# A wait-and-memset before two centrings, single-pass leaf biases, and an attention output computed in two token halves

## The diff under test

Four things. (1) In two of the four norms of a layer (attention norm of half 1, FFN norm of half 0) DVE issues, after the moments are complete, a one-column memset and waits for its end before it subtracts the mean. (2) The attention output of a half is computed in two parts of 256 tokens, in banks 0 and 1; the bias rows of the second part are written between the two parts; each part has its own gelu and addition, with two bn_stats each. (3) The value bias is added in the product K * value and the sign comes from the reduction, so that the small operation that added and negated goes. (4) The leaf biases are kept as fp32r in two parts on 32 rows, high and low, against a one-hot selection that has each leaf twice, so that their products are fp32r; the selection is written once, as fp32r, instead of as bf16 and then copied.

```diff
+            def centred_after_root(l, h, n):
+                dve.wait_ge(S_["var"], norm_count(l, h, n) + 2)
+                own.link(V.memset(after_stats[:, :], 0.0))
+                return centre(h, norm_count(l, h, n) + 2)
...
-            def products(l, h):
+            def products(l, h, s):
...
-                done = own.mark(V.tensor_tensor(z(h, 9), z(h, 8), ps[h][:, 1, :], ALU.mult))
+                done = own.mark(V.scalar_tensor_tensor(z(h, 9), ps[h][:, 1, :], col(V_BV, s), z(h, 8), ALU.add, ALU.mult))
...
-                return own.mark(V.tensor_reduce(kv, by_batch(z(h, 9)), AX_X, ALU.add))
+                return own.mark(V.tensor_reduce(kv, by_batch(z(h, 9)), AX_X, ALU.add, negate=True))
...
-                own.link(V.tensor_scalar(mean, mean, col(V_BV, s), -1.0, ALU.add, ALU.mult))
...
             def sums(l, h, n):
 
                 dve.wait_ge(S_["f_ft"], back_count(l, h, n))
-                dve.wait_ge(S_[("f_og", "f_w2g")[n]], l * 2 + (h + 1))
-                add_residual(h, ps[h][:, 3, :], z(h, 4 + n))
-                stats(h)
+                if n == 1:
+                    dve.wait_ge(S_["f_w2g"], l * 2 + (h + 1))
+                    add_residual(h, ps[h][:, 3, :], z(h, 5))
+                    stats(h)
+                    return
+                for part in range(2):
+                    dve.wait_ge(S_["f_og"], l * 4 + (2 * h + part + 1))
+                    at = token_part(part)
+                    own.link(V.tensor_tensor(yt[:, h].rearrange("p i d -> p (i d)")[:, at], ps[h][:, 3, at], z(h, 4)[:, at],
+                                             ALU.add))
+                    for i in range(part * (TILES // 2), (part + 1) * (TILES // 2)):
+                        own.step(V.bn_stats(stat[:, h, i, 0:6], yt[:, h, i, :]))
...
             def layer(l, s, first=False, final=False):
...
-                scale(l, 1, 0, centred_rows(l, 1, 0))
+                scale(l, 1, 0, centred_after_root(l, 1, 0))
                 sums(l, 0, 1)
                 moments(0, own.n)
-                scale(l, 0, 1, centred_rows(l, 0, 1))
+                scale(l, 0, 1, centred_after_root(l, 0, 1))
...
             def gelu_o(l, h):
-                act.wait_ge(S_["f_o"], l * 2 + (h + 1))
-                nc.scalar.activation(z(h, 4), ps[h][:, 0, :], ACT.Gelu_apprx_tanh).then_inc(S_["f_og"], 1)
+                for part in range(2):
+                    act.wait_ge(S_["f_o"], l * 4 + (2 * h + part + 1))
+                    nc.scalar.activation(z(h, 4)[:, token_part(part)], ps[h][:, part, token_part(part)], ACT.Gelu_apprx_tanh
+                                         ).then_inc(S_["f_og"], 1)
...
             def biases(l, h, s):
 
                 pe.wait_ge(S_["f_den"], l * 2 + (h + 1))
-                bias_rows(h, 0, 0, s)
+                bias_rows(h, 0, 0, s, range(TILES // 2))
                 bias_rows(h, 2, 1, s)
 
             def attn_out(l, h, s):
                 pe.wait_ge(S_["f_u"], l * 2 + (h + 1))
-                for i in range(TILES):
-                    ins = T.matmul(ps[h][:, 0, tok(h, i)], z(h, 12)[:, tok(h, i)], wl[s][:, 3 * D:4 * D], start=False,
-                                   stop=(i == TILES - 1))
-                ins.then_inc(S_["f_o"], 1)
+                for part in range(2):
+                    tiles = range(part * (TILES // 2), (part + 1) * (TILES // 2))
+                    if part == 1:
+                        bias_rows(h, 1, 0, s, tiles)
+                    for i in tiles:
+                        ins = T.matmul(ps[h][:, part, tok(h, i)], z(h, 12)[:, tok(h, i)], wl[s][:, 3 * D:4 * D], start=False,
+                                       stop=(i == tiles[-1]))
+                    ins.then_inc(S_["f_o"], 1)
...
-                keep_warm(8, ps[1][:, 0, :])
+                keep_warm(7, ps[1][:, 0, :])
                 attn_out(l, 0, s)
...
                 turns_back(1)
+                pe.wait_ge(S_["f_og"], l * 4 + 2)
                 keep_warm(4, ps[0][:, 1, :])
                 turns(l, 0, 0)
...
+            own.link(V.tensor_copy(leaf_rows[:, :], leaf_b2[:, :]))
+            V.scalar_tensor_tensor(leaf_rows[:, :], leaf_rows[:, :], kc[0:TREES * QUAD, K_LOW:K_LOW + 1], leaf_b2[:, :],
+                                   ALU.mult, ALU.add).then_inc(S_["p_hot"], 1)
...
-                V.tensor_scalar(selb[:, h], ps[h][0:TREES * QUAD, 2, :], kc[0:TREES * QUAD, K_GOAL:K_GOAL + 1], None,
-                                ALU.is_equal).then_inc(S_["h_stb"], 1)
-            for h in HALVES:
-                dve.wait_ge(S_["h_stb"], h + 1)
-                V.tensor_copy(selt[:, h], selb[:, h]).then_inc(S_["h_stc"], 1)
+                V.tensor_scalar(selt[:, h], ps[h][0:TREES * QUAD, 2, :], kc[0:TREES * QUAD, K_GOAL:K_GOAL + 1], None,
+                                ALU.is_equal).then_inc(S_["h_stc"], 1)
...
-                    T.matmul(ps[h][:, 3, :], leaf_val[r, :], selb[r, h], start=True, stop=True).then_inc(S_["h_lb"], 1)
+                    T.matmul(ps[h][:, 3, :], leaf_val[r, :], selt[r, h], start=True, stop=True).then_inc(S_["h_lb"], 1)
...
-                r = slice(t * QUAD, t * QUAD + LEAVES)
+                r = slice(t * QUAD, (t + 1) * QUAD)
...
-                            ins = T.matmul(bank, leaf_b2[r, :], selt[r, h], start=False, stop=True)
+                            ins = T.matmul(bank, leaf_rows[r, :], selt[r, h], start=False, stop=True)
...
-                                ins = T.matmul(bank[:, tok(h, i)], selt[r, h, tok(h, i)], leaf_b2[r, :],
+                                ins = T.matmul(bank[:, tok(h, i)], selt[r, h, tok(h, i)], leaf_rows[r, :],
```

More of the change, by code:

```diff
@@ L76 @@
 LAG = {"e": 3, "g": 4}
-K_IOTA, K_LANG, K_HEAD, K_LEAF, K_SLOT, K_BAND = 0, 1, 4, 8, 16, 18
+K_IOTA, K_LANG, K_HEAD, K_LEAF, K_SLOT, K_LOW, K_BAND = 0, 1, 4, 8, 16, 17, 18
 K_IDENT, K_ROPEQ, K_ROPEK, K_VMASK = 32, 32 + P, 32 + 2 * P, 32 + 3 * P
@@ L96, in shape_constants @@
     k[:, K_SLOT] = p % QUAD
+    k[:, K_LOW] = -(p % QUAD >= LEAVES).astype(np.float32)
     for t in range(TYPES):
@@ L121, in shape_constants @@
             for right in turns:
-                k[t * LEAVES + node, K_PATH + t * QUAD + leaf] = 1.0 if right else -1.0
+                k[t * LEAVES + node, K_PATH + t * QUAD + leaf::LEAVES][0:2] = 1.0 if right else -1.0
                 node = 2 * node + 1 + right
-            k[t * QUAD + leaf, K_GOAL] = sum(turns)
+            k[t * QUAD + leaf, K_GOAL] = k[t * QUAD + LEAVES + leaf, K_GOAL] = sum(turns)
     return k
@@ L232, in network @@
         leaf_b2 = sb("leaf_b2", [TREES * QUAD, D])
-        leaf_val = sb("leaf_val", [P, P], BF16)
+        leaf_rows = sb("leaf_rows", [TREES * QUAD, D], F32R)
+        leaf_val = sb("leaf_val", [P, P], F32R)
         filler = sb("filler", [P, 1], BF16)
@@ L256, in network @@
         dec = sb("dec", [TREES * LEAVES, 2, HT], BF16)
-        selt = sb("selt", [TREES * QUAD, 2, HT])
-        selb = sb("selb", [TREES * QUAD, 2, HT], BF16)
         with ExitStack() as once:
@@ L267, in network @@
             arena = sb_once("arena", [P, NE1, 2, FF])
+            lora_all = sb_once("lora_all", [TREES * QUAD, 2 * HT])
             Z = [sb_once(f"z{h}", [P, 16, HT]) for h in HALVES]
@@ L276, in network @@
         arena_r = sb("arena_r", [P, NE1, 2, FF], F32R)
+        selt = sb("selt", [TREES * QUAD, 2, HT], F32R)
         Z_R = []
@@ L280, in network @@
             Z_R.append(sb(f"zr{h}", [P, 12, HT], F32R))
-        lora = selt[:, :, :].rearrange("p h n -> p (h n)")[:, 0:FF + D]
+        lora = lora_all[:, 0:FF + D]
         zg = [Z[h][:, 10, 0:TILES * P].rearrange("p (i r k) -> p i r k", i=TILES, r=P // QUAD) for h in HALVES]
@@ L309, in network @@
             g_xl g_w g_hid g_hi g_lo g_acc g_accc g_accd g_gx g_p1 g_p1c g_p2 g_p2c g_sum g_g1 g_g1c g_g2 g_gw g_gl g_ge g_out
-            ld_n h_w h_xl h_sc h_dec h_cnt h_stc h_stb h_lb h_lbc h_hid h_relu h_mask h_hi h_lo h_acc h_accc h_s h_sub h_exp h_pt h_o h_fin"""
+            ld_n h_w h_xl h_sc h_dec h_cnt h_stc h_lb h_lbc h_hid h_relu h_mask h_hi h_lo h_acc h_accc h_s h_sub h_exp h_pt h_o h_fin"""
         for n in names.split():
@@ L335, in second_out, with token_part @@
             return ps[h][:, 0:2, :].rearrange("p b (i n) -> p (b i) n", i=TILES // 2)
+        def token_part(part):
+            return slice(part * (HT // 2), (part + 1) * (HT // 2))
         def spread(ap, n):
@@ L499, in _ @@
                      I[f"L1_ffn_{q}_node_b"].rearrange("(n a) -> n a", a=1), "ld_n")
-                load(leaf_b2[t * QUAD:t * QUAD + LEAVES, :], I[f"L1_ffn_{q}_b2"], "ld_n")
+                for r in range(t * QUAD, (t + 1) * QUAD, LEAVES):
+                    load(leaf_b2[r:r + LEAVES, :], I[f"L1_ffn_{q}_b2"], "ld_n")
             sp.wait_ge(S_["c_pe"], 2)
@@ L831, in _ @@
             copy(node_t[:, :], ps[0][:, 0, 0:TREES * LEAVES], "p_mmc")
-            act.wait_ge(S_["ld_n"], 16 * (1 + 3 * TREES))
+            act.wait_ge(S_["ld_n"], 16 * (1 + 4 * TREES))
```

(37 more changed lines are left out.)

## The program it belongs to

```
for i in range(8):                      # the attention and FFN layers
    Q = elu(x @ Wq[i] + bq[i]) + 1
    K = elu(x @ Wk[i] + bk[i]) + 1
    value = x @ Wv[i] + bv[i]
    KV = sum over tokens of K * value   # per sequence and feature
    Ksum = sum over tokens of K
    V = Q * KV / (Q * Ksum + 1e-6)
    x = ln(gelu(V @ Wo[i] + bo[i]) + x, ln1_s[i], ln1_b[i])
    h = gelu(x @ W1[i] + b1[i])
    x = ln(gelu(h @ W2[i] + b2[i]) + x, ln2_s[i], ln2_b[i])
...
def fff(x, ...):                        # one tree
    walk 4 levels by sign(x . node_w + node_b)  ->  leaf, 0..15
    sel = one_hot(leaf, 16)
    hidden = relu(x @ w1[l] + b1[l]) * sel[l]   # for every leaf l
    return sum over l of hidden[l] @ w2[l]  +  sel @ b2
```

## Baseline

| | |
|---|---|
| median of 3 runs | 641.1 us (639.27 to 641.17) |
| the profiled execution | 641.12 us, its span 639.2 us |
| mean granted TensorE clock | 0.992 of full speed |
| busy share of the span | PE 90%, DVE 68%, ACT 52%, POOL 19% |
| chain that ended last, by engine | PE 65%, DVE 22%, ACT 5%, issue 5%, POOL 2% |
| one layer in the loop | 36.0 us (1/std on POOL starts at 319.38, 355.37, 391.37 us) |
| attention output: 8 matmul passes of 128 columns | 1.05 to 1.16 us |
| gelu, addition, four bn_stats of a half's 512 columns | 0.60, 0.69, 0.88 us |
| a product of V with K: multiplication from PSUM / scalar_tensor_tensor from PSUM | 0.68 / 0.75 us |

### One profiled run, no edit

One profiled execution on the slowest core, in us unless ns is written; L12 is line 12 of the kernel. 1 busy time (PEld: TensorE's weight loads), 2 busy tenths in 40 slices (PEclk: granted clock), 3 DMA queues, 4 the chain that ended last, 5 costly groups with the idle time before them and its releaser, 6 DMA issues.

```text
span 639.2 us, 9419 instructions
## 1 busy us (share of the span) xinstructions
PE 576.2 (90%) x3280; PEld 408.3 (64%) x3280; DVE 431.6 (68%) x1025; ACT 333.9 (52%) x538; POOL 123.7 (19%) x98
## 2 busy tenths in 40 slices
PE   9676999999978989889898989889899997999997
PEld 4565687888853746555563746555567886577787
DVE  4899536577588485666758485666755577597853
ACT  4074234344435565665756565665744343397641
POOL 0320241324000121114120321111012662100000
PEclk9989999999999999999999999999999999899999
DMA  4123804800004010010101010010000000000001
GB/s 107 54 59 75 238 3 115 178 24 0 1 21 145 0 51 1 1 51 1 50 0 50 0 48 2 0 50 0 1 1 2 1 0 1 0 1 1 2 1 34
DMA packets 43898, 21.87 MB, mean 34 GB/s; under 512 B 14656, under 2 KB 40971, under 8 KB 43862
## 3 DMA queue, kind: packets, MB, share of 16 engines
q1 hardware_dynamic: 43862, 21.40, 12.8%
HBM read 20.79 MB, written 0.52 MB: 33 GB/s over the span
## 4 chain that ended last, share of the span: by engine, by line
PE 65%; DVE 22%; ACT 5%; issue 5%; POOL 2%; DVEq 0%; ACTq 0%; POOLq 0%
PE ps L1679 9%; PE ps L1661 9%; PE ps L1755 8%; PE ps L1761 6%; PE ps L1885 5%; PE ps L1909 3%; PE ps L1716 3%; PE ps L1733 3%; PE ps L1412 3%; DVE stat L921 2%; PE ps L1916 2%; PE ps L1741 2%; DVE yt L915 2%; POOL rstd L534 2%; ACT cf L634 2%
## 5 line engine op out<-in xcount | busy, mean ns | idle before, releaser
L534 POOL TENSOR_TENSOR rstd<-mv,minus_half 128x4 f32<-128x4 f32 x34 | 47.8, 1407 | 269.8 <-DVE mv L928 269.8
L729 ACT ACTIVATE zr<-ps 128x512 fp32r<-128x512 f32 x96 | 57.4, 598 | 81.2 <-PE ps L1661 77.6
L1175 DVE SCALAR_TENSOR_TENSOR zr<-ps,zr 128x512 fp32r<-128x512 f32 x96 | 64.6, 690 | 49.5 <-ACT zr L729 49.1
L1761 PEld LDWEIGHTS ps<-wl,z 128*128 128x128 f32 x512 | 64.0, 192 | 17.5 <-ACT z L799 8.7
L1755 PE MATMUL ps<-cf,wl 128*128 128x512 f32 x128 | 65.3, 612 | 6.9 <-ACT cf L634 6.9
L915 DVE TENSOR_TENSOR yt<-ps,z 128x512 f32<-128x512 f32 x32 | 22.1, 692 | 68.7 <-ACT z L804 41.0
L1761 PE MATMUL ps<-wl,z 128*128 128x128 f32 x512 | 68.4, 276 | 0.0
L1412 PE MATMUL ps<-filler 128*128 128x512 bf16 x217 | 55.2, 395 | 0.9 <-POOL filler L523 0.9
L799 ACT ACTIVATE z<-ps,vl 128x512 f32<-128x512 f32 x64 | 43.1, 687 | 24.1 <-PE ps L1755 23.9
L1679 PE MATMUL ps<-zr 128*128 128x512 f32 x144 | 47.5, 412 | 7.9 <-DVE zr L1175 7.7
L1716 PE MATMUL ps<-cf,wl 128*128 128x512 f32 x96 | 44.6, 600 | 6.4 <-ACT cf L634 6.4
(11 more groups left out here) (264 smaller groups left out, 1148.6 us busy)
## 6 DMA issues: line engine op xcount, KB each, us to landing
wl<-in_L_attn_W SPq DMA_DIRECT2D x16, 256.0 KB
big<-in_L_cond_weight SPq DMA_DIRECT2D x32, 64.0 KB, 1.8
arena<-in_L_cond_expert_wi SPq DMA_DIRECT2D x1, 1024.0 KB, 6.6
arena<-in_L_cond_expert_wo SPq DMA_DIRECT2D x4, 256.0 KB, 7.6
big<-in_L_ffn_q_w SPq DMA_DIRECT2D x2, 512.0 KB, 5.4
big<-in_L_ffn_k_w SPq DMA_DIRECT2D x2, 512.0 KB, 7.3
tree_v<-in_L_ffn_v_w SPq DMA_DIRECT2D x2, 512.0 KB, 6.8
arena<-in_L_cond_share_wi SPq DMA_DIRECT2D x1, 768.0 KB, 6.9
```

Of the source, the lines that this page charges most:

```text
L534: nc.gpsimd.tensor_tensor(rstd[:, half, :], mv[:, half, :, 1], minus_half[:, :], ALU.pow).then_inc(S_["rstd"], 1)
L729: nc.scalar.activation(hidden_part(h, n, 0), ps[h][:, n % 2, :], ACT.Relu).then_inc(S_[k + "_hi"], 1)
L1175: V.scalar_tensor_tensor(hidden_part(h, n, 1), ps[h][:, n % 2, :], 0.0, hidden_part(h, n, 0), ALU.max, ALU.subtract).then_inc(S_[k + "_lo" ...
L1761: ins = T.matmul(ps[h][:, 2, tok(h, i)], z(h, c)[:, tok(h, i)], wl[s][:, 4 * D + FF + c * D:4 * D + FF + (c + 1) * D], start=False, stop=( ...
```

## A guess before measuring

One engine at a time bounds the chain: DVE and TensorE alternate in layers, TensorE alone paces the trees. 5.2 - 1.4 + 4.9 = 8.7 us gained, so 632.4 us, range 628.0 to 637.0, faster 0.91.

## Measured

Faster: a run takes 1.6% less time than it did.

The changed kernel takes 631.3 us (median of 4 runs, 630.5 to 633.32) against 641.13 us before (4 runs): ratio 0.984, 95% interval 0.981 to 0.988, so 1.6% faster, 9.8 us. The profiled execution has a span of 629.3 us, 9.9 us less than before.

The account below looks back on a forecast made before the run.

Parts of the forecast that it names:

- 3.8 us net: Layers: 5.2 us gained at half 1's wait, less 1.4 us lost in eight layers through half 0's attention output.
- 4.9 us for the trees and the rows' preparation: Trees: bias products 3.3 us, products after them 0.8, third tree and leaf numbers about 1.2, less 0.4 for preparing rows.
- Half 1's wait: TensorE's 1.02 us idle for half 1's scaled rows: 0.75 us gained in six layers, 0.35 us in two, 5.2 us.
- the step from bf16 back to fp32: Half 1's attention output: 0.2 us of the roughly 0.25 us that the bias product between the parts costs TensorE.
- the memset should give 0.5 us in six layers: Loop layers: memset holds the centring back, so POOL's power takes 1.01 us instead of 1.53.
- 0.36 was forecast: Half 0's attention output: its early part gains nothing, as next projections wait for its last product; 0.36 us more per layer.
- The removed small operation: Each layer: 0.23 us saved by the removed operation, less 0.07 us for the slower product, set against half 0's loss.
- Half 0's parts were counted as a loss in all eight layers: Half 0's split, less the removed operation's saving: net loss 0.15 to 0.2 us a layer, 1.4 us in eight layers.
- The trees: Leaf bias products: 1.05 us each in fp32, 0.23 us in fp32r; four give 3.3 us.
- the 0.2 us that the next three products lose: Trees, after each of four bias products: 0.2 us counted as saved with fp32r, 0.8 us in all.
- The leaf numbers' products: Trees: as fp32r, counted with the third tree's eight short bias products as a gain of about 1.2 us.
- DVE did not swallow any of it: Slower case, 645 us: DVE, near its limit, swallows most of the trees' gain, memset fails, split only costs; slower 0.04.

## Looking back

### Why the prediction was right, and where its terms were off

The forecast was 632.4 us; 631.3 us was measured. The gain has two sources. The main one is that TensorE no longer waits for half 1's scaled rows in the eight layers: in a loop layer its idle time of 1.02 us and the 0.33 us that its first products lost behind the wait are both gone, and the six loop layers alone are 5.45 us shorter of 9.9. The other is the leaf biases as fp32r products, 3.3 us in the trees. The total hid two terms that were off in opposite directions, so that it came within 1.1 us of the measured time is in part luck: 3.8 us net were forecast for the layers and 6.8 came, 4.9 us for the trees and the rows' preparation, and 3.1 came.

**Half 1's wait: mechanism right, size too small.** The forecast was 0.75 us in a loop layer, the idle 1.02 us less 0.25 us for the bias product between the parts. From half 0's affine to half 1's turn the chain lost 0.72 us, so that much was right. What had no term is the turn itself: the same four passes take 0.77 us behind a wait and 0.44 us in a running stream. This 0.33 us came on top in each loop layer, some 2 us. The rows came 1.10 us earlier, 0.52 from the shorter power and 0.58 from the two parts, whose gelu, addition and statistics overlap. The 0.2 us that the fp32 products behind the bias rows lose was put down to the step from bf16 back to fp32. The size was right (0.64 us for 0.44 us) and the reason wasn't: behind bf16 filler products on all 128 rows the four fp32 turns take 0.45 us and lose nothing. What the bias product has of its own is its 3 rows.

**The memset: the effect is real, the cause named for it isn't needed.** The forecast let the memset hold the centring back and so bring the power from 1.53 to 1.01 us. The power did fall to 1.01 us. But with the centrings called as before and the rest of the change kept, it was 1.01 us too in half 1's attention norm, and the kernel took 630.9 us; with a bare second wait it took 631.35 us. The rest of the change had moved the centring's start behind the power's already; which of its edits did, no run separates. So the step "the memset should give 0.5 us in six layers" credits an edit that was not needed. What the order is worth shows when the attention output is whole and the centring held back: a loop layer takes 35.25 us, against 35.99 before, of which 0.22 us is the removed operation; the remaining 0.52 us is the difference of the two powers. The short power is worth that much there; whether it takes the memset or the wait is not shown, as no run had the whole attention output and the rest of the change with the centrings called as before. Beside the split neither is needed. What a long power would cost beside the split is not shown either, since it didn't arise.

**The two parts: two thirds of half 1's gain from them is paid in half 0.** With the attention output whole and the memset kept, a loop layer is just 0.17 us longer than in the changed kernel: the parts earn 0.52 us in half 1 and cost 0.35 us in half 0. Half 0's product with the bias rows in between takes 1.56 us for 1.17, and half 1's projections queue behind it: the stretch from half 0's product to half 1's affine grew from 1.69 to 2.04 us, by 0.35 us, where 0.36 was forecast. With half 0 whole and half 1 in parts the loop layer fell from 35.08 to 34.73 us and the kernel to 629.5 us. The removed small operation, 0.23 us less 0.07 us for the slower product, was forecast as 0.16 us and gave 0.22 us.

**Layer 0 was forecast wrong in sign.** Half 0's parts were counted as a loss in all eight layers. In layer 0 the chain goes not through the next projections but through half 0's own gelu, addition and statistics, and from the start of the values operation to the power it took 4.29 us instead of 4.76: a gain of 0.47 us. With half 0 whole again it took 4.75 us.

**The trees: sized by the wrong row.** The forecast took an fp32r product of 512 columns from the stream around it (0.23 us) and counted the 0.2 us that the next three products lose as a cost of fp32. Measured: 0.42 us, and the 0.2 us stayed. On 96 rows instead of 32 the same products take 0.24 us, the three behind them 0.71, and the kernel 1.6 us less. So both are the cost of going to 32 rows and back, which the change kept. Under "Key Properties" the Trainium skill's page "TensorEngine Tiling (Array Packing)" says that changing the tiling mode drains TensorE. If a product on 32 rows among full ones is such a change, the trace agrees, with 0.18 us on the way in and 0.19 us on the way out; the mode itself is not seen in a trace. The leaf numbers' products got 0.13 us a pair slower as fp32r (0.66 for 0.53), where a gain had been counted. Four bias products 2.52 us, the third tree's 0.98 us, less 0.26 us for two pairs of leaf numbers, make 3.24 us of the 3.32 measured. DVE did not swallow any of it: the chain runs through TensorE from one tree to the next.

### What to carry to other kernels

When an idle gap ahead of TensorE closes, count the slow first products behind the gap as well, here 0.33 us for 1.02 us of idle time. Split an operation only where its first part unblocks something: in half 1 and in layer 0 it did, in half 0 of the other layers the next work waits for the last product, and the split is a pure cost of 0.35 us. Price a product over few rows from a measured one with as few, not from the stream of full ones around it (0.42 us on 32 rows, 0.24 us on 96).

### What the runs showed of the hardware

Which of two engines starts first, by hundredths of a microsecond, decides half a microsecond. The power on POOL (128x4) and the centring on DVE (128x512, two SBUF operands) wait for the same count of one semaphore. Over the 256 powers from layer 0 on in the profiles of all eight kernels, 143 had the centring begin 0.01 to 0.59 us behind them and took 1.01 to 1.12 us; 113 had it begin between 0.03 us ahead and 0.01 us behind, and took 1.53 to 1.77 us. At 0.01 us there was one of each. A changed instruction elsewhere in DVE's program flips the order: with the centrings called as before the change, behind the split attention output, half 1's came 0.02 to 0.03 us late and its power took 1.01 us, while in the kernel before the same call came 0.02 to 0.03 us early, for 1.53 us. Which instruction does it, no run separates. The Trainium skill's page "GPSIMD Engine Reference" says under "Key points" that POOL shares its SBUF interfaces with VectorE and contends with DVE instructions that have two SBUF inputs. The trace agrees, with 0.52 us. In it the start decides: a centring of 0.69 us that begins 0.02 us late runs beside a power of 1.01 us.

A product on a few rows among products on all 128 rows costs time on the way in and on the way out. In fp32r on 32 rows it is 0.18 us in (0.42 us for 0.24) and 0.19 us out (0.90 for 0.71). In bf16 on 3 rows, the bias rows of the attention output, it is about 0.1 us in (0.21 us for 256 columns, where 256 columns more or less in a pair of such products make 0.10 us) and 0.20 us out (the four passes behind them 0.64 us for 0.44). It is the rows and not the type: on 96 rows both all but vanish (0.24 us, where full products take 0.23, and 0.71 us for 0.68), and four fp32 turns behind bf16 filler products on 128 rows take 0.45 us.
